# A scan, attention and mixture-of-experts block: two token chains' routing work moved to earlier slots, the gate fed from normalised tokens, results fetched at another step

## The diff under test

Five things are changed together. (1) In the late stages VectorE, not GpSimd, adds the scaled result to the left state (`finish_late`, with semaphores of its own), VectorE's second sum is split in two, `soften` runs ahead of the scaling, and ScalarE makes the guess of the root right behind the squares instead of behind the next stage's transposed state. (2) Pair 0's chain of work after its scan moves forward by one or two positions, its placement from position 35 to 33, so that its scatter has two more positions at five transfers each. (3) Pair 1's work after its scan is ordered anew: chain 2's product q*v goes from GpSimd to VectorE at position 39, the residual is added in PSUM, the squares are taken on VectorE, and the root is refined on GpSimd. (4) For both pairs the gate is taken from the normalised tokens: they are transposed, and the copy out of PSUM applies scale and shift per channel (`mod_t`); the modulated rows that are scattered are made beside it on GpSimd. (5) The fetch of the first two chains' results moves from step 30 to step 22 of pair 1, their store from 34 to 33.

```diff
@@ -59,7 +59,7 @@
-    FETCH_AT, STORE_AT = 30, 34
+    FETCH_AT, STORE_AT = 22, 33
@@ -312,26 +320,26 @@
         for pair in range(PAIRS):
             b0, b1 = 2 * pair, 2 * pair + 1
             at = order.index((b1, LEVELS - 1)) + 1
-            put(at - 1, "qv", b0)
             if pair < PAIRS - 1:
-                put(at, "turn", "qv", b0)
+                put(at - 1, "qv", b0)
+                put(at - 1, "turn", "qv", b0)
                 put(at, "qv", b1)
-                put(at + 1, "apply", "proj", b0)
-                put(at + 1, "spread", b0)
-                put(at + 1, "turn", "qv", b1)
-                put(at + 1, "normalise", b0)
-                put(at + 2, "modulate_wide", b0)
-                put(at + 2, "apply", "proj", b1)
-                put(at + 2, "spread", b1)
-                put(at + 2, "normalise", b1)
-                put(at + 3, "modulate_wide", b1)
-                put(at + 3, "turn", "h2", b0)
-                put(at + 4, "apply", "gate", b0)
-                put(at + 4, "turn", "h2", b1)
-                put(at + 5, "apply", "gate", b1)
-                put(at + 5, "choose", pair)
-                put(at + 5, "count", pair)
-                placed = at + 6
+                put(at, "apply", "proj", b0)
+                put(at, "spread", b0)
+                put(at, "turn", "qv", b1)
+                put(at, "normalise", b0)
+                put(at + 1, "apply", "proj", b1)
+                put(at + 1, "spread", b1)
+                put(at + 1, "turn", "h2", b0)
+                put(at + 1, "normalise", b1)
+                put(at + 1, "modulate_wide", b0)
+                put(at + 2, "apply", "gate", b0)
+                put(at + 2, "turn", "h2", b1)
+                put(at + 2, "modulate_wide", b1)
+                put(at + 3, "apply", "gate", b1)
+                put(at + 3, "choose", pair)
+                put(at + 3, "count", pair)
+                placed = at + 4
                 put(placed, "second_exp", pair)
                 put(placed, "weigh", pair)
                 put(placed, "place", pair)
@@ -343,30 +351,33 @@
                     put(load_at, "load", pair * CHUNKS + chunk)
             else:
 
+                put(at - 1, "qv_own", b0)
+                put(at - 1, "turn", "qv", b0)
                 put(at, "finish_own", b1)
                 put(at, "qv_own", b1)
-                put(at, "proj", b0)
-                put(at, "proj_out", b0)
-                put(at, "proj", b1)
-                put(at, "residual", b0)
-                put(at, "squares", b0)
-                put(at, "proj_out", b1)
-                put(at, "variance", b0)
+                put(at, "apply", "proj", b0)
+                put(at, "centre", b0)
+                put(at, "variance_own", b0)
                 put(at, "inverse_power", b0)
-                put(at, "residual", b1)
-                put(at, "modulate_pool", b0)
-                put(at, "steps", 2)
-                put(at, "squares", b1)
-                put(at, "variance", b1)
+                put(at, "steps", 1)
+                put(at, "turn", "qv", b1)
+                put(at, "steps", 1)
+                put(at, "apply", "proj", b1)
+                put(at, "centre", b1)
+                put(at, "variance_own", b1)
+                put(at, "normalise_own", b0)
                 put(at, "inverse_power", b1)
-                put(at, "modulate", b1)
-                put(at, "shift", b0)
-                put(at, "shift_own", b1)
                 put(at, "steps", 3)
-                put(at, "gate", b0)
+                put(at, "turn", "h2", b0)
+                put(at, "modulate_wide", b0)
+                put(at, "normalise_own", b1)
                 put(at, "steps", 1)
-                put(at, "gate", b1)
+                put(at, "apply", "gate", b0)
                 put(at, "steps", 1)
+                put(at, "turn", "h2", b1)
+                put(at, "modulate_wide", b1)
+                put(at, "steps", 1)
+                put(at, "apply", "gate", b1)
                 put(at, "choose", pair)
                 put(at, "steps", 2)
                 put(at, "second_exp", pair)
@@ -741,36 +751,31 @@
...
+                pool.wait_ge(spread_parts[b], 2)
+                steps = iter(range(1, 6))
+                tt(st[:, 3], st[:, 1], minus_half[:], ALU.pow).then_inc(wide_root_ready[b], 1)
...
+                tt(st[:, 7], st[:, 6], st[:, 3], ALU.mult).then_inc(wide_root_ready[b], 1)
 
             def modulate_wide(b):
-                pool.wait_ge(normal_parts[b], J)
-                tt(v_sb[:, b], v_sb[:, b], mod[:, b, CB:CB + 1, :].to_broadcast([P, J, C]),
-                   ALU.mult).then_inc(wide_scaled[b], 1)
-                pool.wait_ge(wide_scaled[b], 1)
-                tt(h2[:, b * J:(b + 1) * J, 0:C], v_sb[:, b], mod[:, b, SB:SB + 1, :].to_broadcast([P, J, C]),
-                   ALU.add).then_inc(h2_ready[b], 1)
+                s = b % 2
+                pool.wait_ge(normal_parts[b], J if b < 2 else 1)
+                if b >= 2:
+
+                    pool.wait_ge(scattered[b - 2], 16 * 2 * J)
+                into = h2[:, s * J:(s + 1) * J, 0:C]
+                tt(into, v_sb[:, b], mod[:, b, CB:CB + 1, :].to_broadcast([P, J, C]), ALU.mult).then_inc(h2_scaled, 1)
+                pool.wait_ge(h2_scaled, b + 1)
+                tt(into, into, mod[:, b, SB:SB + 1, :].to_broadcast([P, J, C]), ALU.add).then_inc(h2_ready[b], 1)
@@ -836,8 +841,9 @@
                 if n + 1 < STAGES and not waits_for_neighbour(n + 1):
                     products(n + 1, range(0, 2))
                 run_beside(n, {"scatter_early": scatter})
-                if 1 <= n < STAGES:
+                if 1 <= n <= LAST_EARLY + 1:
                     finish(n - 1)
+                run_beside(n, {"qv": qv})
@@ -866,6 +872,10 @@
...
                 act.wait_ge(full, b // 2 + 1)
+                if b == 0:
+                    for i in range(2):
+                        at = slice(3 * C + i * B, 3 * C + (i + 1) * B)
+                        nc.scalar.activation(mod_t[:, i], ps_t[:, at], ACT.Copy, bias=float(i)).then_inc(mod_t_ready, 1)
@@ -970,11 +975,18 @@
             def turn_out(what, b):
                 h_t_free(("turn", what, b))
                 act.wait_ge(v_full, v_use["turn", what, b] + 1)
-                nc.scalar.activation(h_t[:], ps_v[:], ACT.Copy).then_inc(v_free, 1)
+                if what == "qv":
+                    nc.scalar.activation(h_t[:], ps_v[:], ACT.Copy).then_inc(v_free, 1)
+                else:
+                    act.wait_ge(mod_t_ready, 2)
+                    nc.scalar.activation(h_t[:], ps_v[:], ACT.Identity, scale=mod_t[:, 1, b:b + 1],
+                                         bias=mod_t[:, 0, b:b + 1]).then_inc(v_free, 1)
 
             def apply_out(what, b):
                 act.wait_ge(t_full, t_use["apply", what, b] + 2)
-                if what == "proj":
+                if what == "proj" and b >= 2:
+                    nc.scalar.activation(x_sb[:, b].rearrange("p j c -> p (j c)"), ps_t[:], ACT.Copy).then_inc(t_free, 2)
+                elif what == "proj":
                     for j in range(J):
                         nc.scalar.activation(x_sb[:, b, j], ps_t[:, j * C:(j + 1) * C], ACT.Copy,
@@ -1086,6 +1081,7 @@
                     run_beside(n, behind)
                 else:
                     square_out(n)
+                    root_guess(n)
                     run_beside(n, behind)
@@ -1171,6 +1167,10 @@
...
+                if b == 0 and a == 0:
+                    for i, m in enumerate((SB, CB)):
+                        nc.tensor.matmul(ps_t[:, 3 * C + i * B:3 * C + (i + 1) * B], wmod_sb[:, m * C:(m + 1) * C],
+                                         ct_silu[:], start=True, stop=True)
@@ -1291,28 +1280,33 @@
 
             def turn(what, b):
 
-                pe.wait_ge((qv_ready if what == "qv" else h2_ready)[b], 1)
+                if what == "qv":
+                    pe.wait_ge(qv_ready[b], 1)
+                else:
+                    pe.wait_ge(normal_parts[b], J if b < 2 else 1)
                 pe.wait_ge(v_free, v_use["turn", what, b])
+                src = q_sb if what == "qv" else v_sb
                 for j in range(J):
-                    src = q_sb[:, b, j] if what == "qv" else h2[:, b % 2 * J + j, 0:C]
-                    last = nc.tensor.transpose(ps_v[:, j * P:(j + 1) * P], src, eye[:])
+                    last = nc.tensor.transpose(ps_v[:, j * P:(j + 1) * P], src[:, b, j], eye[:])
                 last.then_inc(v_full, 1)
 
             def apply(what, b):
 
-                pe.wait_ge(v_free, v_use["turn", TURNED[what], b] + 1)
                 pe.wait_ge(t_free, t_use["apply", what, b])
                 if what == "proj":
-                    pe.wait_ge(w_out_ready, 1)
                     pe.wait_ge(x_in[b], 16)
-                    for half in range(2):
-                        slots = range(half * J // 2, (half + 1) * J // 2)
```

(151 more changed lines are left out.)

82 lines of the change are left out of this document (17 added, 65 removed).

## The program it belongs to

```python
x = L0_attn_x                                   # (B=4, T=1024, C=128)
mod = (silu(c) @ wmod).reshape(B, 6, 1, C)      # sa, ca, ga, sb, cb, gb
ga, gb = signed_at_least_a_quarter(ga), signed_at_least_a_quarter(gb)
h = layernorm(x) * (1 + ca) + sa
x = x + ga * attn(h)
h = layernorm(x) * (1 + cb) + sb
x = x + gb * ffn(h)

def attn(h):                                    # W: the orthogonal factor of W_scan_raw
    q, v = h @ W_up.T, h @ W_v.T
    d = 1
    while d < T:                                # 10 levels of a scan along the tokens
        left = concat([identity x d, q[:, :-d]])
        q = combine(left, q, W); d *= 2
    return (q * v) @ W_proj.T

def combine(left, right, W):                    # 4 lanes of 32 per token
    v = (left + right) @ W
    att = softmax(left_lane . right_lane / sqrt(32))          # 4x4 per token
    return left + rms_norm(att @ v_lanes) / (1, 2, 3, 4)

def ffn(h):                                     # 8 experts, the best 2 per token
    probs = softmax(h @ gate_w); weights, experts = top_2(probs), normalised
    return sum over experts of weight * (gelu(h @ w1[e]) @ w2[e])
```

## Baseline

| | before |
|---|---|
| median of 3 runs | 864.04 us (856.74 to 864.11) |
| the profiled execution: its time, and the span of its trace | 863.82 us, 862.0 us |
| busy share of PE, VectorE, ScalarE, GpSimd | 81%, 69%, 33%, 78% |
| stretch 580 to 640 us (late stages): VectorE, GpSimd, PE busy | 42.64, 54.84, 43.36 of 60 us |
| stretch 640 to 700 us (between the scan and the steady steps): the same | 25.97, 31.57, 38.07 of 60 us |
| stretch 720 to 740 us (steady steps): PE, ScalarE, GpSimd busy | 20.00, 12.19, 15.53 of 20 us |

### One profiled run, no edit

One profiled execution on the slowest core, in us unless ns is written; L12 is line 12 of the kernel. 1 busy time (PEld: TensorE's weight loads), 2 busy tenths in 40 slices (PEclk: granted clock), 3 DMA queues, 4 the chain that ended last, 5 costly groups with the idle time before them and its releaser, 6 DMA issues. The chain is left out here.

```text
span 862.0 us, 12171 instructions
## 1 busy us (share of the span) xinstructions
PE 696.1 (81%) x3918; PEld 518.5 (60%) x3918; DVE 593.3 (69%) x865; ACT 284.3 (33%) x750; POOL 676.3 (78%) x538
## 2 busy tenths in 40 slices
PE   5769998888888889889879868657753799999980
PEld 3557765655565555455455546434433799999970
DVE  6666899989999999999997767997563540000033
ACT  3332322222222222232224632111122466656640
POOL 6898599988899988988997787779983737777751
PEclk9889999989999998898998878987896799999996
DMA  9910011011011111111110000112114247777774
GB/s 277 201 40 26 25 50 49 24 49 50 27 48 49 36 38 49 44 30 50 36 38 27 25 27 25 35 33 63 36 34 117 76 127 229 209 235 229 215 258 157
DMA packets 56516, 73.15 MB, mean 85 GB/s; under 512 B 7156, under 2 KB 32804, under 8 KB 56456
## 3 DMA queue, kind: packets, MB, share of 16 engines
q1 hardware_dynamic: 50728, 62.76, 25.8%
q0 software_dynamic: 4544, 9.38, 3.1%
q10 hardware_dynamic: 1184, 0.24, 0.1%
HBM read 34.72 MB, written 16.66 MB: 60 GB/s over the span
## 5 line engine op out<-in xcount | busy, mean ns | idle before, releaser
L1150 PE MATMUL ps_h<-terms,eye 128*128 128x512 f32 x480 | 258.6, 696 | 91.4 <-DVE terms L1557 91.4
L1150 PEld LDWEIGHTS ps_h<-terms,eye 128*128 128x128 f32 x480 | 102.2, 224 | 220.9 <-issue 210.4
L676 POOL TENSOR_TENSOR prod<-left,keys 128x768 f32<-128x768 f32 x124 | 222.4, 1818 | 8.3 <-POOL keys L644 4.3
L685 POOL TENSOR_TENSOR q_sb<-left,z 128x512 f32<-128x512 f32 x78 | 97.3, 1270 | 62.0 <-DVE z L1533 61.9
L1557 DVE TENSOR_TENSOR terms<-att,ps_v 128x1024 f32<-128x1024 f32 x120 | 138.9, 1212 | 0.6 <-DVE att L1546 0.2
L949 ACT ACTIVATE z_sq<-ps_h 128x512 f32<-128x512 f32 x80 | 47.7, 597 | 273.3 <-PE ps_h L1150 273.3
L737 POOL DMA_INDIRECT back_y<-prod,back_row x78 | 76.5, 981 | 40.8 <-ACT prod L1059 22.0
L1490 DVE TENSOR_REDUCE score<-prod 128x48 f32<-128x1536 f32 x62 | 105.7, 1744 | 1.6 <-POOL prod L676 1.6
L1709 DVE TENSOR_TENSOR v_sb<-v_sb,q_sb 128x1024 f32<-128x1024 f32 x4 | 4.9, 1229 | 136.7 <-DMA q_sb<-back_y 136.7
L1276 PE MATMUL ps_h<-rows_t,w_now 128*128 128x128 f32 x624 | 85.3, 281 | 4.2 <-DMA w_now<-in_L_ffn_w_dram 4.2
L1287 PE MATMUL ps_y<-w_sb,hid_t 128*128 x624 | 85.3, 281 | 2.9 <-ACT prod L1059 2.4
(11 more groups left out here) (239 smaller groups left out, 1003.0 us busy)
## 6 DMA issues: line engine op xcount, KB each, us to landing
w_now<-in_L_ffn_w_dram SPq DMA_DIRECT2D x78, 256.0 KB
left<-q_sb SPq DMA_DIRECT2D x36, 224.0 KB
prod<-sorted_h SPq DMA_DIRECT2D x18, 260.0 KB, 3.7
sorted_h<-terms SPq DMA_DIRECT2D x2, 1300.0 KB, 19.8
sorted_h<-terms SPq DMA_DIRECT2D x2, 1235.0 KB, 18.2
x_sb<-in_L_attn_x_dram SPq DMA_DIRECT2D x4, 512.0 KB, 6.4
v_sb<-back_y SPq DMA_DIRECT2D x4, 512.0 KB, 5.3
q_sb<-back_y SPq DMA_DIRECT2D x4, 512.0 KB, 6.1
```

What stands on the lines that cost most here:

```text
L676: tt(prod[:, n % 2, :, l], l4[:, :, l:l + 1, :].to_broadcast([P, J, KEYS, HD]), keys[:], ALU.mult).then_inc(pool_prod, 1)
L685: tt(q_sb[:, b, at], left[:, n % LEFTS, at], z[:, n % 2, at], ALU.add).then_inc(ready, 1)
L1150: last = nc.tensor.matmul(ps_h[:, half], eye[:], terms[:, half * J // 2:(half + 1) * J // 2, :, m], start=(m == 0), stop=(m == KEYS - 1))
```

## Forecast, written ahead of the run

The prediction saw no full engine in late stages or between scan and pair 1's choice, with 30-odd expert steps pacing the time afterwards. Late stages, tail, extra step and fetch: 864 - 4 - 15 - 2 + 1 = 844 us, range 834 to 855.

## Timing with the edit

Run time went down by 1.7%.

The changed kernel takes 849.16 us (median; 847.24 to 851.62) against 863.95 us: ratio 0.9833, 95% interval 0.9805 to 0.986, some 14.5 us less. The two profiled executions span 862.0 and 847.1 us. The table follows both traces through the same points (starts of instructions, us).

The account below looks back on a forecast made before the run.

Parts of the forecast that it names:

- The tail: 28 us instead of 43 from q*v of chain 3 to the choice: From chain 3's q*v to pair 1's choice of experts: 28 us estimated instead of 43, 15 saved.
- the freed q*v: Chain 2's q*v, behind GpSimd's scatters until 655.9, goes to VectorE before the scan's end: 6 us.
- the modulation: Pair 1's modulation on GpSimd, one pass of which takes 2.35 us, leaves the gate's path: 5 to 7 us.
- The early stages keep their work, and the late stages save 4 us: In the scan: early stages, filled by GpSimd, keep their work; nine late stages together save 4 us.
- Adds on VectorE might lengthen each late round: Late rounds 1.2 us longer, scatter positions more, ordered expert steps stall behind norms: 873 us; slower by over 1%: 0.04.
- One more expert step done, 1.9 us: Before pair 1's tokens are ready, eight expert steps instead of seven are done: 1.9 us more gained.
- Fetch and store moved, 1 us worse: Earlier fetch holds up another expert product; the store stands ahead of two weight loads instead of one: 1 us worse.

## Afterwards

### Why the prediction was right in its time and wrong in several of its terms

The main cause of the 14.5 us is the stretch between the scan's end and the choice of experts of the last two chains: 46.65 us before, 28.36 after (from the scaling of the last stage to the first pass of the choice). Three parts of the change carry it, each shown by a run that takes that part away:

- With q*v of chain 2 put back behind the scan (still on VectorE), the stretch was 37.5 us and the kernel took 858.81 us, 8 to 11 us more than the changed kernel.
- With the gate taken from the modulated rows again, and nothing else changed against a run that makes those rows earlier and took 844.3 us on the same chip, the stretch was 37.7 us instead of 28.4 and the kernel took 853.07 us, 6 to 9 us more.
- With pair 0's work in its slots of before, 12 transfers stood behind the scan and TensorE waited 6.41 us for pair 0's rows, with chain 3's transposes behind that wait. The stretch was 36.4 us and the kernel took 853.78 us, 4 to 7 us more.

Each of the three alone puts 8 to 9 us back, together more than the 18.3 us by which the stretch became shorter. So they are not to be summed; each opens the way for the next.

A small part of the 18.3 us is TensorE's clock. In the kernel before it stood still for 13.12 us until GpSimd's q*v was done:

```profile
655.93 1.97 PE L1107 MATMUL ps_t<-eye,q_sb 128*128 128x128 f32 x8 [13.12 <-POOL q_sb L689]
```

The granted clock was 0.50 (1.2 GHz) from 650 to 658 us, and chain 2's transposes and projection took 1.97 and 2.77 us, chain 3's right behind them 1.04 and 2.02. In the changed kernel the granted clock was 1.00 (2.4 GHz) from 645 to 680 us.

Point by point:

- *The tail: 28 us instead of 43 from q*v of chain 3 to the choice.* Right in direction, somewhat low, and with one cause left out: from the end of chain 3's q*v it was 42.9 us before (649.92 to 692.83) and 24.6 after (650.30 to 674.92), 18.3 saved instead of 15. The estimate priced the freed q*v at 6 us and the modulation at 5 to 7; the runs that put one of them back have the choice 9.2 and 9.3 us later. Pair 0's earlier slots had no term in the estimate, though with the slots of before only 10.2 of the 18.3 us were saved. That it came out near is in part luck: the prices were low, and a cause was missing. Chain 2's norm starts 12.8 us sooner (650.24 instead of 663.01); with q*v put back it starts at 658.82, so most of this is q*v, which now runs under the last stage. What the residual added in PSUM brings was not tested by itself.
- *The early stages keep their work, and the late stages save 4 us.* This step failed: the scan ended 0.4 us later instead of 4 us sooner. The late rounds did get shorter: a run with the slots of before needed 190.56 us from stage 28 to stage 39 instead of 196.53. What the split sum, the earlier guess and the add on VectorE bring in this was not taken apart. But two of pair 0's jobs now stand in stages that were counted as untouched. GpSimd's q*v stands before the next products at position 28, and stage 28 takes 14.8 us instead of 12.9; it took 14.8 with the slots of before too, so this comes from its new place in GpSimd's list and not from the slots. And ScalarE's residual and squares stand ahead of the next stage's copies at position 29, as this timeline of the changed kernel shows:

```profile
455.73 0.21 ACT L994 ACTIVATE stat<-stat 128x8 f32<-128x8 f32 x1
...
456.00 2.07 PE L1123 MATMUL ps_t<-eye_and,q_sb 128*128 128x128 f32 x8 [2.57 <-ACT stat L994]
...
459.91 0.21 ACT L1014 ACTIVATE stat<-stat 128x8 f32<-128x8 f32 x1
460.03 0.58 ACT L892 ACTIVATE both_t<-ps_t 128x512 f32<-128x512 f32 x1
461.18 0.60 ACT L892 ACTIVATE both_t<-ps_t 128x512 f32<-128x512 f32 x1 [0.57 <-PE ps_t L1132]
...
472.55 0.29 DVE L1509 TENSOR_REDUCE total<-expo 128x32 f32<-128x128 f32 x1 [3.16 <-ACT expo L1069]
```

  TensorE waits for the PSUM tile that ScalarE is copying out, the copies of the next state come only after ScalarE's last statistic at 459.91, VectorE later waits 3.16 us for ScalarE's exponentials, and stage 29 takes 21.2 us (452.74 to 473.89) instead of 14.4. It is not that position 29 is a bad place for this work: with the work one position later the kernel took 849.33 us, the same, since stage 31 then paid with 22.3 us, as it also did with the slots of before. What the earlier slots do cost in the scan is 3.3 us (193.82 us from stage 28 to stage 39 instead of 190.56). By the traces the likely cause is the two further positions with five transfers: there GpSimd's list is full, and the round takes 16.8 us, while a round without transfers took 14.8 (stage 33 with the slots of before). No run changes the number of transfers alone. Timeline of GpSimd in such a round of the changed kernel:

```profile
599.93 1.82 POOL L661 TENSOR_TENSOR keys<-q_sb 128x768 f32<-128x768 f32 x1
601.88 7.67 POOL L676 TENSOR_TENSOR prod<-left,keys 128x384 f32<-128x384 f32 x8
...
609.86 1.04 POOL L734 DMA_INDIRECT sorted_h<-h,row  x1 [0.15 <-POOL h L717]
```

  The prediction also called the early stages filled by GpSimd. VectorE is the fuller engine there: from 80 to 440 us of the trace before it is busy for 338 of 360 us, GpSimd for 312.
- *Adds on VectorE might lengthen each late round* (the named way to the other side, whose 873 us the prediction does not add up). They did not: the finish took 1.29 us there instead of 2.49 on GpSimd, and the rounds with five transfers beside them took 16.8 us instead of 17.3 to 18.6.
- *The choice was left at its length of before.* This term was missing. It took 8.9 us instead of 4.1, because GpSimd's modulated rows, which used to come before the gate, now run beside the choice: two of its passes took 3.03 and 2.23 us instead of 0.29. With the rows made earlier the passes were back at 0.29 us and the kernel took 844.3 us. The same meeting stood in the trace of before, where a pass of 8 elements per partition took 2.30 us beside GpSimd's 2.35. The Trainium skill, "SBUF — State Buffer", section "SBUF: two separate sides", says that VectorE and GpSimd share a pair of ports as an exclusive lock, that a VectorE pass with two inputs in SBUF takes it against a GpSimd pass that reads SBUF, and that whichever starts first has it for its whole instruction while the other waits. The trace agrees on the length of the wait: the two VectorE passes end 0.16 and 0.14 us after GpSimd's. It does not agree on the order as recorded: the first VectorE pass is recorded as starting at 677.51 us, 0.51 us before the GpSimd pass, and it was the one that waited.
- *One more expert step done, 1.9 us.* From the last pass of the choice to the load of the last pair's rows it was 55.3 us before and 52.6 after, 2.8 us less: right in direction and near in size, though no run shows this step alone.
- *Fetch and store moved, 1 us worse.* The weights were held up 4.70 us instead of 4.22, and with the old steps the kernel took 847.76 us against 849.16, no measurable difference.

So 4.4 us that the scan missed and 4.8 us that the choice lost stand against 3.3 us more from the tail and 0.8 from the steps behind it, some 5 us in all; that is why 844 was forecast and 849 measured. That misses went both ways kept the time near.

### What to carry to other kernels

Work that is moved out of a critical stretch has to be followed on each engine's list to its new place: here one stage that had been counted as untouched took 21.2 us instead of 14.4. When an operation leaves the critical path but stays on its engine, ask which pass of a neighbouring engine it now runs beside; TensorE's idle time behind the choice, not the choice's own share of the span, is where this one showed. And the first step of a tail that can run under the last stage of the loop before it is worth more than its own length: q*v of chain 2 is one pass of 1.22 us on VectorE, and put back behind the scan it brought the choice 9.2 us later, 2.9 of them through TensorE's clock.

### What the runs showed of the hardware

A VectorE pass of 128 elements per partition, 0.29 us alone, took 3.03 us beside a GpSimd pass of 2.36 us; with GpSimd's modulated rows made earlier a 1.23 us normalisation took 3.35 us beside one of 2.35 us, while a reduction with one input, recorded wholly inside a GpSimd pass (675.90 us, inside 674.87 to 677.05), kept its 0.29 us. TensorE ran its next groups at a granted clock of 0.50 to 0.51 (1.2 GHz) after standing still for 13.12, 8.30 and 5.50 us: eight transposes took 1.97 us instead of 1.04, eight expert products 1.91 instead of 1.06.
